# Scores of the next group one slot later at the start of attention, and a feed-forward stage written out inside a branch

## The diff under test

Where the "maxima" group is group 1 (step 1 alone), its score halves are computed in slot i + 1 instead of slot i, on TensorE only. The other engines keep their order. The feed-forward stage of TensorE moves from behind the branch into both of its variants, and its loop over groups 1 to 6 is unrolled; the other engines keep their loops.

```diff
@@ step(), slots i = 0 to 10
                             score_half(0, use(0, "exp", attend) + i, attend, i, SCORE_ROWS_M, True, with_masks)
-                        if maxima and i < 2 * GB:
-                            if i % GB == 0:
-                                pe.wait_ge(stack_in[maxima.start % 2][i // GB], 16 * STACK_DMAS * (round_of(maxima) + 1))
-                            score_half(*max_use(maxima, i), maxima, i, SCORE_ROWS, False, with_masks)
+                        m = i - (1 if maxima and maxima.start == 1 else 0)
+                        if maxima and 0 <= m < 2 * GB:
+                            if m % GB == 0:
+                                pe.wait_ge(stack_in[maxima.start % 2][m // GB], 16 * STACK_DMAS * (round_of(maxima) + 1))
+                            score_half(*max_use(maxima, m), maxima, m, SCORE_ROWS, False, with_masks)
                         if value and i < 2 and not keys_ahead:
                             keys(value, i)
@@ behind the opening steps
+                def feed_forward():
+
+                    group_ffn(0, True, LAG)
+                    for g in range(1, G):
+                        group_ffn(g, g + 1 < G)
+
                 with pe.If(any_masked < 1):
                     pipeline(pe, partial(step, False), 1)
+                    feed_forward()
                 with pe.Else():
                     pipeline(pe, partial(step, True), 1)
-
-                group_ffn(0, True, LAG)
-                with pe.Fori(1, G - 1) as g:
-                    group_ffn(g, True)
-                group_ffn(G - 1, False)
+                    feed_forward()
```

## What the kernel has to compute

```python
# x, ctx: (32, 128, 256)
n = layernorm(x)
Q, K, V = n @ W_q.T, ctx @ W_k.T, ctx @ W_v.T          # 16 heads of 16
scores = Q K^T / 4 - slope[h] * (query_pos - key_pos)  # (32, 16, 128, 128)
scores = where(mask == 0, -inf, scores)
m = max(scores); e = exp(scores - m)
x = x + (e / (1 + sum(e))) V @ W_o.T
h = layernorm(x) @ W_exp + b_exp                       # 1024 wide
h = butterfly(gelu(butterfly(h, up) + up_bias), down)
out = x + h @ W_con + b_con + down_bias
```

## Where the time went without the edit

| | |
|---|---|
| median of 3 runs | 498.0 us (497.68 to 498.52) |
| the profiled execution | 497.1 us, span 495.3 us |
| granted TensorE clock, mean | 0.975 |
| TensorE (PE) busy | 459.3 us, 93% |
| VectorE (DVE) busy | 318.9 us, 64% |
| ScalarE (ACT) busy | 280.1 us, 57% |
| GpSimd (POOL) busy | 185.8 us, 38% |
| chain that ended last | PE 71%, DVE 10%, DMA 6%, issue 2% |

### Profiler output for the unedited kernel

One profiled execution on the slowest core, in us unless ns is written; L12 is line 12 of the kernel. 1 busy time (PEld: TensorE's weight loads), 2 busy tenths in 40 slices (PEclk: granted clock), 3 DMA queues, 4 the chain that ended last, 5 costly groups with the idle time before them and its releaser, 6 DMA issues.

```text
span 495.3 us, 11171 instructions
## 1 busy us (share of the span) xinstructions
PE 459.3 (93%) x4244; PEld 382.4 (77%) x4244; DVE 318.9 (64%) x648; ACT 280.1 (57%) x533; POOL 185.8 (38%) x323
## 2 busy tenths in 40 slices
PE   8687959999999999999988988999999999999996
PEld 3553647978878787786866767999898989898985
DVE  4898739686887968878597575353544454535342
ACT  3432427677776877766588883454444453535352
POOL 3626225277585776744068502120303030303010
PEclk9977979999999999999999998999999999999999
DMA  8979797987859495778920000010101010101011
GB/s 282 320 217 268 197 229 235 265 228 217 234 165 233 149 234 141 201 197 279 261 49 6 2 1 3 1 43 1 42 0 42 0 42 0 42 0 42 8 36 42
DMA packets 28927, 61.36 MB, mean 124 GB/s; under 512 B 5090, under 2 KB 22242, under 8 KB 25314
## 3 DMA queue, kind: packets, MB, share of 16 engines
q1 hardware_dynamic: 28884, 60.77, 43.2%
HBM read 42.80 MB, written 17.56 MB: 122 GB/s over the span
## 4 chain that ended last, share of the span: by engine, by line
PE 71%; DVE 10%; DMA 6%; POOL 4%; SPq 4%; issue 2%; ACT 2%; DVEq 0%; POOLq 0%
PE psum L1426 19%; PE psum L1446 19%; PE psum L1235 14%; PE psum L1176 7%; PE psum L1191 4%; SPq L530 2%; DVE neg_max L918 2%; PE psum L1201 2%; PE psum L1212 2%; PE psum L1156 2%; DMA odd_stack_mem<-pos_scr 2%; PE psum L1263 2%; POOL project_mem L674 1%; DMA project_mem<-in_down_factors 1%; POOL project_mem L677 1%
## 5 line engine op out<-in xcount | busy, mean ns | idle before, releaser
L1122 DVE TENSOR_TENSOR attend_mem<-odd_stack_mem,attend_mem 128x512 fp32r<-128x512 f32 x64 | 50.9, 796 | 79.5 <-ACT attend_mem L894 79.5
L1426 PE MATMUL psum<-project_mem,value_mem 128*128 128x512 f32 x384 | 99.5, 401 | 2.3 <-issue 1.5
L893 ACT ACTIVATE odd_stack_mem<-psum,hid_bias 128x512 f32<-128x512 f32 x64 | 44.0, 687 | 101.8 <-PE psum L1426 100.0
L1446 PEld LDWEIGHTS psum<-attend_mem,attend_mem 128*128 128x128 f32 x768 | 97.7, 191 | 3.8
L1446 PE MATMUL psum<-attend_mem,attend_mem 128*128 128x256 f32 x768 | 99.9, 283 | 0.0
L918 DVE TENSOR_REDUCE neg_max<-psum 128x4 f32<-128x512 f32 x128 | 81.7, 681 | 18.6 <-PE psum L1176 18.0
L1426 PEld LDWEIGHTS psum<-project_mem,value_mem 128*128 128x128 f32 x384 | 69.9, 191 | 16.5 <-issue 1.7
L715 POOL TENSOR_TENSOR odd_stack_mem<-x_all,bias_sum 128x1024 f32<-128x1024 f32 x8 | 19.5, 2434 | 154.3 <-DMA out_x<-odd_stack_mem 135.3
L739 ACT ACTIVATE exps_mem<-psum 128x512 f32<-128x512 f32 x128 | 68.8, 592 | 6.8 <-PE psum L1176 6.6
L1176 PE MATMUL psum<-odd_stack_mem,odd_stack_mem 102*128 102x128 bf16 (+1 forms) x512 | 41.4, 221 | 7.0 <-DMA odd_stack_mem<-pos_scr 5.1
L1176 PE MATMUL psum<-attend_mem,attend_mem 102*128 102x128 bf16 (+1 forms) x512 | 44.1, 224 | 3.0 <-DVE project_mem L943 1.1
(11 more groups left out here) (116 smaller groups left out, 735.5 us busy)
## 6 DMA issues: line engine op xcount, KB each, us to landing
part_scr<-project_mem SPq DMA_DIRECT2D x32, 384.0 KB, 4.4
attend_mem<-part_scr SPq DMA_DIRECT2D x16, 384.0 KB
odd_stack_mem<-part_scr SPq DMA_DIRECT2D x16, 384.0 KB
x_all<-in_x SPq DMA_DIRECT2D x8, 512.0 KB, 5.6
project_mem<-in_ctx_t SPq DMA_DIRECT2D x8, 512.0 KB, 6.8
attend_mem<-part_scr SPq DMA_DIRECT2D x16, 256.0 KB
odd_stack_mem<-part_scr SPq DMA_DIRECT2D x16, 256.0 KB
out_x<-odd_stack_mem SPq DMA_DIRECT2D x8, 512.0 KB, 2.9
```

Source lines behind the costliest of these rows:

```text
L893: nc.scalar.activation(gf[:, buf], HB[buf], ACT.Gelu, bias=hid_bias[:, c:c + 1])
L1122: nc.vector.tensor_tensor(gl[:, buf], gf[:, buf], gh[:, buf].bitcast(F32), ALU.subtract)\
L1426: last = nc.tensor.matmul(HB[c % HID_BUFS], w[:, k, cols], t[:, k, :], start=(n == 0), stop=(n == 5))
L1446: last = nc.tensor.matmul(Y[b // 2][:, (b % 2) * DM:(b % 2 + 1) * DM], t[:, c % HID_BUFS, tok], w[:, c, :], start=(c == 0 and i == 0 and b ...
```

## A guess before measuring

The prediction took TensorE, busy for 93% of the span, to bound the kernel. Its terms summed as 498.0 + 1.5 - 1.5 = 498.0, leaning to faster: predicted 497.8 us, range 495.6 to 499.8.

## On the chip

The edit cost 1.5% of the run time.

| | before | after |
|---|---|---|
| median | 498.19 us (497.68 to 498.52, 4 runs) | 505.63 us (504.75 to 506.5, 4 runs) |
| ratio | | 1.0146, 95% interval 1.0122 to 1.017 |
| the profiled execution | 497.1 us, span 495.3 us | 504.75 us, span 503.0 us |
| granted clock, mean | 0.975 | 0.974 |
| TensorE busy | 459.3 us | 458.0 us |

The kernel became slower by 7.4 us. TensorE is busy for as long as before, so on balance what came is idle time. In step 1 products do take longer; in the stretch from 25 us to the first score of attention they take 28.43 us instead of 30.04, at a granted clock of 0.86 instead of 0.83.

What follows compares the result with a forecast made beforehand.

Steps and rivals of the forecast that it cites:

- the +1.5 us for step 1: Step 1 of attention: new stalls against an earlier start make the step end 1 to 2.5 us later, taken as +1.5.
- 2.5 us of new waits for normalisations: Step 1, TensorE waiting on VectorE: stalls near 1.9 us at the second normalisation and 0.6 at the third, no recovery.
- The mechanism of the waits: Step 1: the gating reduction is fed when TensorE wants its result; about 2.5 us of VectorE work against 0.6 of TensorE.
- strongest case to the slow side: Step 1: full stall in all three places with the clock still low, +3.5 - 1.5, kernel 500.0 us; slower given 0.23.
- The gain at the start: Start of attention: keys and scores partly fill the 5.14 us hole; start earlier by 0.3 (clock low) to 1.7 us (high).
- The join: Where the branch variants meet before feed-forward: writing the stage out removes TensorE's 1.53 us idle, -1.5; jump moves under final store.

Runs made afterwards that it cites:

- the six further kernels: Follow-ups: lag alone, written-out stage alone, VectorE lagging too, only first score half later, normalisation first, and that with rows moved ahead; 506.45, 499.34, 498.64, 497.79, 499.93, 499.16 us.

## Afterwards

### Why the prediction was wrong

The prediction was 497.8 us with a range of 495.6 to 499.8; the kernel took 505.63 us. It had a loss of 1.5 us in step 1 of attention balanced by a gain of 1.5 us where the two variants of the branch join. Measured in the two profiled executions, step 1 took 6.33 us more, and the join with what it moved elsewhere gave back about 0.3 us.

**The main cause.** The lag puts the normalisations that TensorE needs in slots 4, 6 and 8 of step 1 behind a reduction on VectorE that TensorE feeds only in that same slot. TensorE then waited 1.88, 2.08 and 0.48 us where it had waited 0.50 us in all. With the lag alone the kernel took 506.45 us, ratio 1.0145 to the kernel before, as much as with the whole change (1.0146). With the lag kept and the normalisation merely put ahead of the reduction on VectorE, it took 499.93 us; with VectorE's reductions a slot later as well, 498.64 us.

**The term that failed is the +1.5 us for step 1.** It was made of 2.5 us of new waits for normalisations less about 1 us gained at the start. In the 6.33 us measured there are 3.94 us of such waits, 2.82 us of longer or moved products, and 0.4 us less at the start.

**The mechanism of the waits was seen, not all of its size.** The prediction put 1.9 us at the second normalisation and 0.6 us at the third, leaving the first at its old length. The second and third came as forecast within 0.2 us. The first grew from 0.50 to 1.88 us, and to 2.08 us with the lag alone. The prediction gave no reason to leave it out: the reduction ahead of the first normalisation, the fourth, is also fed only in the slot in which TensorE asks for the result. Its strongest case to the slow side had the full wait in all three places, priced at 3.5 us, so 500.0 us. By its own 1.9 us for a full wait that is 5.2 us more than before, less 0.3 us at the start 4.9, and the sum about 501.4 us. So even this case was summed up too low, and it puts no price on a low clock behind the waits.

**The term that was left out is the low clock later in the step.** The prediction thought of the clock only at the hole at the start of the step, where TensorE waits for the stack of group 1. Between slot 4 and the value products 2.82 us of TensorE's added time are products: one score half that moved there, about 0.45 us, and the rest, about 2.4 us, a granted clock of 0.81 instead of 1.00. Which wait brings it differs from one execution to the next. In the changed kernel a score half took 1.06 us instead of 0.61 from just behind a 2.67 us wait for the rows of maxima, ahead of the first wait for a normalisation, and was back at 0.61 us ahead of the second wait, behind which it stayed so. With the lag alone the clock was high behind a wait of 1.39 us for the rows and fell behind each of the two waits of 2.08 us for a normalisation. With VectorE's reductions late as well, and no wait for a normalisation left, it fell behind a 2.27 us wait for the rows, with a granted clock of 0.86 over the stretch. With the normalisation put first the stretch ran at 1.00, behind a wait of 1.85 us for the rows. So the waits for normalisations are shown to cost their own length, and how much of the low clock of the changed kernel is theirs stays open. The Trainium skill, "TensorE: Matmul & The Clock Gate", part 1, says that the clock is gated by how busy TensorE has recently been; this case's rows agree as far as every low stretch named here stands behind a wait, none shorter than 2.08 us, though the second wait of the changed kernel, also 2.08 us, is followed by none.

**The gain at the start was none.** A start earlier by 0.3 to 1.7 us was expected; the prediction then has the step end 1 to 2.5 us later, where its own 2.5 us less these give 0.8 to 2.2. The hole behind the first score half, where TensorE waits for the stack of group 1, shrank from 5.14 to 2.67 us, but TensorE then stood 2.67 us at slot 4 for the rows of maxima of group 0, which the DMA queue moves behind the second half of the stack. From the first score to slot 4 it took 16.17 us instead of 16.56, and the 0.4 us are the score half that the lag moved out of this stretch. The prediction never looked at this transfer. It is not the last limit either: in the kernel that has the lag with the normalisation first, moving the rows ahead in the queue took that wait away, and TensorE waited 1.14 us for VectorE's first normalisation, with step 1 shorter by only 0.15 us. With only the first score half later and no lag behind it, step 1 was 1.34 us shorter than before, but the time of the kernel, 497.79 us, cannot be told from that before (ratio 0.999, 0.9961 to 1.0019).

**The join.** That TensorE's 1.53 us of idle time at the join would go was right, in both kernels that have the stage written out. In the traces of the six kernels with the loop that hole was 1.06 to 1.58 us long. That the loop itself costs nothing visible was right too: TensorE had no wait between the join and its last product, looped or written out. That the whole hole would be gained was wrong. The prediction let the jump move "under the final addition and store" at no price. With the jump at the end, instructions were fetched beside the last store, three packets in the changed kernel, and the store landed in 3.9 us instead of 2.9; from the last addition to the end it took 5.87 us instead of 4.82, and the feed-forward stage 0.22 us more. That gives back 1.27 of the 1.53 us. With the stage written out alone it was two packets and 3.4 us, and the kernel took 499.34 us, ratio 0.9999 (0.9976 to 1.0021), which leaves room for a gain of 1.2 us but not of 1.5. In the traces of the six kernels with the loop, the one before among them, no instructions were fetched beside the last store and it landed in 2.9 us each time. That the fetch is what delays it fits all eight traces and was not tried by itself. The Trainium skill, "Runtime: NRT & Kernel Launch", section "Instruction fetch mechanics", says that instructions are prefetched in sequence and that a taken branch out of the current window forces a fetch before the engine can go on; the hole at the join that went with the jump agrees with it.

**What of the profile's difference is not the change.** The two profiled executions also differ by 2.60 us before attention begins. In the six further kernels, with and without the lag, the first score came between 62.2 and 63.9 us, against 61.52 before and 64.12 after, so this part moves from one execution to the next and what sets it was not isolated. The same holds for 1.55 us at the first twelve hidden products, just ahead of the join: they took 4.58 us before and 3.03 us after, and in the six further kernels one or the other, with the lag and without it. Both are read from single executions; the verdicts rest on medians over 4 to 12 runs of each changed kernel.

### What to carry to other kernels

When one engine's part of a software pipeline is shifted by a slot, go through the queue of every engine that it feeds and ask what stands behind the shifted item there; if the shifting engine wants one of those things in the same slot, it waits there for a round trip, as TensorE did at three places here. Either shift the consumer's items too, or put what is wanted first ahead of what comes late: here the order of two items on VectorE was worth 6.5 us. A hole that is filled gains only up to the next wait, so look up when the next transfer and the next engine's result arrive before counting the gain. A new wait of some 2 us on TensorE may also bring a stretch at the low clock: here that was worth about as much as one such wait, and it came behind some of them and not behind others, so give it a range and not a fixed price.

### What the runs showed of the hardware

Waits of about 2 us in otherwise dense work could be followed by a stretch at the low clock, with products up to 1.7 times as long, while TensorE was busy again: with the lag alone, a score half took 1.06 us at 83.31 us, behind a wait that ended at 81.57 us, and was back at 0.61 us at 86.68 us. It did not follow every time: a wait of 2.08 us in the changed kernel, and one of 1.85 us with the normalisation first, were followed by none.

A jump at the end of TensorE's program, behind its last work, came with instruction packets beside the last store, which landed 0.5 us later with two of them and 1.0 us later with three; without them it landed in 2.9 us in six traces of six.
